# Two product pairs of a step go through a PSUM bank, chunk by chunk, with VectorE doing the low parts

## The diff under test

A third kind, D, is added. VectorE multiplies one chunk of 512 columns into a PSUM bank, ScalarE rounds it from there to SBUF, and VectorE subtracts the rounded part from the bank to get the low part; then the same is done with the second chunk, through the same bank. TensorE makes its six passes for the pair together, five pairs later. D pairs take no slot of the ring of products and no work of GpSimd. Each step with layer 1 has two: pairs 8 and 11. Up to step 23 the counts become 8 P, 7 N and 2 D, from step 24 on 10 P, 5 N and 2 D; several P and N pairs change places. The bank comes from letting the transposed x and the mix factor share one. SPLIT stays at 13 pairs, NATIVE goes from 11 to 8.

```diff
--- before.py
+++ after.py
@@ -44,15 +44,17 @@
 LAST = [max(j for j in range(NP) if g in PAIRS[j][0]) for g in range(NG)]
 
 
+
 GATHER_STEPS = (NBLK - 1) * TPB
-KIND_GATHER = "PNPNN" "PNPNPNPNPNPN"
-KIND_AFTER = "PNPPN" "PPNPPNPPNPPN"
+KIND_GATHER = "PNPNN" "PNPDPNDPNPNP"
+KIND_AFTER = "PNPPN" "PPNDPPDPNPNP"
 KINDS = [KIND_GATHER if s < GATHER_STEPS else KIND_AFTER for s in range(TILES + 1)]
-SPLIT = [j for j in range(NP) if "P" in (KIND_GATHER[j], KIND_AFTER[j])]
+SPLIT = [j for j in range(NP) if {"P", "D"} & {KIND_GATHER[j], KIND_AFTER[j]}]
 NATIVE = [j for j in range(NP) if "N" in (KIND_GATHER[j], KIND_AFTER[j])]
 RING = 6
 PARTS = 5
-LO_LAG = 2
+LO_LAG = {"P": 2, "D": 5}
+BANK_PARTS = 2
 GATHERS_PER_STEP = 7
 ROW_BLOCKS = 2
 LEFTS = 3
@@ -79,6 +81,10 @@
 AT = {sj: n for n, sj in enumerate(ALL)}
 PARTED = [sj for sj in ALL if KINDS[sj[0]][sj[1]] == "P"]
 PART_AT = {sj: n for n, sj in enumerate(PARTED)}
+BANKED = [sj for sj in ALL if KINDS[sj[0]][sj[1]] == "D"]
+BANK_AT = {sj: n for n, sj in enumerate(BANKED)}
+RINGED = [sj for sj in ALL if sj not in BANK_AT]
+RING_AT = {sj: n for n, sj in enumerate(RINGED)}
 WHOLE = [sj for sj in ALL if KINDS[sj[0]][sj[1]] == "N"]
 WHOLE_AT = {sj: n for n, sj in enumerate(WHOLE)}
 
@@ -118,6 +124,8 @@
         prod = sb("prod", [P, RING, 2, COLS], F32)
         prod_hi = sb("prod_hi", [P, PARTS, 2, COLS], F32R)
         prod_lo = sb("prod_lo", [P, PARTS, 2, COLS], F32R)
+        bank_hi = sb("bank_hi", [P, BANK_PARTS, 2, COLS], F32R)
+        bank_lo = sb("bank_lo", [P, BANK_PARTS, 2, COLS], F32R)
         w_full = sb("w_full", [P, len(NATIVE), 2, C], F32)
         w_hi = sb("w_hi", [P, len(SPLIT), 2, C], F32R)
         w_lo = sb("w_lo", [P, len(SPLIT), 2, C], F32R)
@@ -156,7 +164,8 @@
         acc1 = pb("acc1", [P, COLS], F32)
         right = pb("right", [P, BANKS, COLS], F32)
         x_bank = pb("x_bank", [P, COLS], F32)
-        mix_bank = pb("mix_bank", [P, COLS], F32)
+        mix_bank = x_bank
+        p_bank = pb("p_bank", [P, COLS], F32)
 
         ids_in = sem("ids_in")
         gathered = [sem(f"gathered{m}") for m in range(NBLK)]
...
@@ -208,6 +221,14 @@
         W0_DMAS = 2 * sum(2 * b + 1 for b in range(NBX))
         W1_DMAS = NA * NBY
 
+        def wait_made(engine, s, j):
+
+            last = AT[s, j]
+            engine.wait_ge(multiplied, sum(1 for sj in RINGED if AT[sj] <= last))
+            banked = sum(1 for sj in BANKED if AT[sj] <= last)
+            if banked:
+                engine.wait_ge(bank_made, 2 * banked)
+
         def layer_closed(engine, s, layer):
 
             js = range(NP0) if layer == 0 else range(NP0, NP)
@@ -215,6 +236,8 @@
             whole = [j for j in js if KINDS[s][j] == "N"]
             engine.wait_ge(parts_done, PART_AT[s, parted[-1]] + 1)
             engine.wait_ge(whole_done, WHOLE_AT[s, whole[-1]] + 1)
+            if any(KINDS[s][j] == "D" for j in js):
+                engine.wait_ge(banks_done, BANK_AT[s, max(j for j in js if KINDS[s][j] == "D")] + 1)
 
         @block.sync
         def _(sp):
@@ -247,7 +270,7 @@
                 if t >= 1:
                     sp.wait_ge(left_in, 16 * NA * t)
                 if t >= LEFTS:
-                    sp.wait_ge(multiplied, AT[t - LEFTS + 1, NP - 1] + 1)
+                    wait_made(sp, t - LEFTS + 1, NP - 1)
                 for a in range(NA):
                     sp.dma_start(left[:, slot * NA + a, :],
                                  x_dram[slot, U * a:U * (a + 1), :].unsqueeze(0).broadcast_to([V, U, COLS])) \
@@ -266,7 +289,7 @@
             def low(s, j):
                 n = PART_AT[s, j]
                 pool.wait_ge(hi_ready, n + 1)
-                nc.gpsimd.tensor_tensor(prod_lo[:, n % PARTS], prod[:, AT[s, j] % RING],
+                nc.gpsimd.tensor_tensor(prod_lo[:, n % PARTS], prod[:, RING_AT[s, j] % RING],
                                         prod_hi[:, n % PARTS].bitcast(F32), ALU.subtract).then_inc(lo_ready, 1)
 
             pool.wait_ge(ids_in, 16)
@@ -308,8 +331,7 @@
                 if t % TPB == 0:
                     pe.wait_ge(gathered[m], 16 * F)
                 if t >= 1:
-                    pe.wait_ge(x_stored, t)
-                    pe.wait_ge(x_lo, t)
+                    pe.wait_ge(mix_ready, t)
                 for k in range(KT):
                     at = m % ROW_BLOCKS * K + t % TPB * KT + k
                     last = nc.tensor.transpose(x_bank[0:F, k * P:(k + 1) * P], rows[:, :, at], ident[:])
@@ -317,8 +339,7 @@
 
             def make_mix(t):
                 pe.wait_ge(x_lo, t + 1)
-                if t >= 1:
-                    pe.wait_ge(mix_ready, t)
+                pe.wait_ge(x_stored, t + 1)
                 nc.tensor.matmul(mix_bank[:], pick[:, PICK_MIX, :], xs[:], start=True, stop=True) \
                     .then_inc(mix_made, 1)
 
@@ -332,7 +353,7 @@
                     src = ys[:, t % 2, :]
                     used = (t + 1, LAST[g - NGX]) if t + 1 < TILES else (t, LAST[g])
                 if used is not None:
-                    pe.wait_ge(multiplied, AT[used] + 1)
+                    wait_made(pe, *used)
                 nc.tensor.matmul(right[:, g % BANKS, :], pick[:, PICK_RIGHT[RIGHT[g][1]], :], src,
                                  start=True, stop=True).then_inc(right_ready, 1)
 
@@ -345,9 +366,11 @@
                     pe.wait_ge(y_lo, s)
                 if j == NP0 and s >= 2:
                     pe.wait_ge(z_summed, s - 1)
-                slot = AT[s, j] % RING
+                if KINDS[s][j] == "D":
+                    return
+                slot = RING_AT[s, j] % RING
                 if KINDS[s][j] == "N":
-                    pe.wait_ge(multiplied, AT[s, j] + 1)
+                    pe.wait_ge(multiplied, RING_AT[s, j] + 1)
                     n = NATIVE.index(j)
                     final = j == (NP0 - 1, NP - 1)[layer] and not open_parts
                     nc.tensor.matmul(acc, w_full[:, n, 0, :], prod[:, slot, 0, :], start=first, stop=False)
@@ -364,7 +387,19 @@
 
             def low(s, j, closes):
                 acc = (acc0 if j < NP0 else acc1)[:]
-                n, part = SPLIT.index(j), PART_AT[s, j]
+                n = SPLIT.index(j)
+                if KINDS[s][j] == "D":
+                    k = BANK_AT[s, j]
+                    at = k % BANK_PARTS
+                    for e in range(2):
+                        pe.wait_ge(bank_los, 2 * k + e + 1)
+                        nc.tensor.matmul(acc, w_hi[:, n, e, :], bank_hi[:, at, e, :], start=False, stop=False)
+                        nc.tensor.matmul(acc, w_lo[:, n, e, :], bank_hi[:, at, e, :], start=False, stop=False)
+                        last = nc.tensor.matmul(acc, w_hi[:, n, e, :], bank_lo[:, at, e, :], start=False,
+                                                stop=(closes and e == 1))
+                    last.then_inc(banks_done, 1)
+                    return
+                part = PART_AT[s, j]
                 pe.wait_ge(lo_ready, part + 1)
                 nc.tensor.matmul(acc, w_hi[:, n, 0, :], prod_lo[:, part % PARTS, 0, :], start=False, stop=False)
                 nc.tensor.matmul(acc, w_hi[:, n, 1, :], prod_lo[:, part % PARTS, 1, :], start=False, stop=closes) \
@@ -391,13 +426,16 @@
                     if present(s, j):
                         layer = int(j >= NP0)
                         main(s, j, [q for q in late if q[0] == s and (q[1] >= NP0) == layer])
-                        if KINDS[s][j] == "P":
+                        if KINDS[s][j] != "N":
                             late.append((s, j))
-                    while late and (late[0][0] < s and late[0][1] - NP <= j - LO_LAG or
-                                    late[0][0] == s and late[0][1] <= j - LO_LAG):
-                        ls, lj = late.pop(0)
+                    for ls, lj in list(late):
+                        if lj - NP * (s - ls) > j - LO_LAG[KINDS[ls][lj]]:
+                            continue
+                        late.remove((ls, lj))
                         end = NP0 - 1 if lj < NP0 else NP - 1
-                        more = [x for x in range(lj + 1, end + 1) if KINDS[ls][x] == "P"]
+                        more = [q for q in late if q[0] == ls and (q[1] < NP0) == (lj < NP0)] or \
+                            [x for x in range(lj + 1, end + 1) if KINDS[ls][x] != "N" and (ls, x) not in late
+                             and ls == s and x > j]
                         low(ls, lj, not more and (s > ls or j >= end))
             while late:
                 ls, lj = late.pop(0)
...
@@ -465,14 +503,16 @@
             def multiply(s, j):
                 g, a = PAIRS[j]
                 t = s if j < NP0 else s - 1
-                n = AT[s, j]
-                slot = n % RING
                 if j in FIRST:
                     dve.wait_ge(right_ready, group_count(t, max(g)))
+                if KINDS[s][j] == "D":
+                    return
+                n = RING_AT[s, j]
+                slot = n % RING
```

(47 more changed lines are left out.)

## The program it belongs to

```python
e = jnp.stack([tbl_0[ids[:, 0]], ..., tbl_47[ids[:, 47]]], axis=1)      # 512 x 48 x 32
x0 = jnp.transpose(e, (0, 2, 1))
xk = x0
for i, (W, b) in enumerate(((W0, b0), (W1, b1))):
    fv = xk.shape[2]
    cross = jnp.einsum('bkf,bkg->bkfg', x0, xk).reshape(x.shape[0], K, F * fv)
    z = jax.nn.relu(jnp.einsum('bkc,cd->bkd', cross, W) + b)            # d = 128
    if i != 1:
        xk, direct = jnp.split(z, 2, axis=2)
    else:
        direct = z
    results.append(direct)
z = jnp.concatenate(results, axis=2).sum(axis=1)
h = jnp.concatenate([z, dense_ctx], axis=1)
h = jnp.maximum(h @ W_top1 + b_top1, 0.0)
h = jnp.maximum(h @ W_top2 + b_top2, 0.0)
y = h @ W_top3
```

## Where the time went without the edit

| what | value |
|---|---|
| median of 3 runs | 1036.47 us |
| profiled execution, its own time | 1038.11 us |
| its span | 1036.3 us |
| TensorE matmul busy | 947.2 us (91%) |
| VectorE busy | 749.5 us (72%) |
| ScalarE busy | 413.4 us (40%) |
| GpSimd busy | 854.2 us (82%) |
| chain that ended last | PE 90%, POOL 5%, DMA 2%, issue 2% |

### Profiler output for the unedited kernel

One profiled execution on the slowest core, in us unless ns is written; L12 is line 12 of the kernel. 1 busy time (PEld: TensorE's weight loads), 2 busy tenths in 40 slices (PEclk: granted clock), 3 DMA queues, 4 the chain that ended last, 5 costly groups with the idle time before them and its releaser, 6 DMA issues.

```text
span 1036.3 us, 9650 instructions
## 1 busy us (share of the span) xinstructions
PE 947.2 (91%) x3196; PEld 595.4 (57%) x3196; DVE 749.5 (72%) x752; ACT 413.4 (40%) x530; POOL 854.2 (82%) x480
## 2 busy tenths in 40 slices
PE   0016999999999999999999999999999999999989
PEld 0003666666666666666666666666666666666655
DVE  2205887777788887777788877777787888787760
ACT  0402444433443444443343444343345455555432
POOL 6745998888679888888678988888679999999971
PEclk9999999999999999999999999999999999999999
DMA  6223222232122232222112322222112222222000
GB/s 149 43 60 82 70 69 69 70 70 48 39 53 66 69 70 69 70 69 55 41 45 66 70 69 68 70 69 66 35 38 61 65 65 65 65 65 65 1 1 0
DMA packets 44727, 61.62 MB, mean 59 GB/s; under 512 B 9414, under 2 KB 18102, under 8 KB 44679
## 3 DMA queue, kind: packets, MB, share of 16 engines
q1 hardware_dynamic: 34754, 56.16, 21.3%
q0 software_dynamic: 6144, 3.16, 2.3%
q10 hardware_dynamic: 3780, 1.70, 0.7%
HBM read 57.83 MB, written 3.15 MB: 59 GB/s over the span
## 4 chain that ended last, share of the span: by engine, by line
PE 90%; POOL 5%; DMA 2%; issue 2%; SPq 1%; DVE 0%; ACT 0%; DVEq 0%; POOLq 0%; ACTq 0%
PE acc L353 22%; PE acc L354 21%; PE acc L360 13%; PE acc L362 13%; PE acc L370 6%; PE acc L369 6%; PE right L336 6%; POOL rows L262 4%; PE x_bank L315 1%; DMA left<-x_dram 1%; PE mix_bank L322 1%; PE right L410 1%; SPq L252 1%; DMA x_dram<-x_full 0%; DVE prod L493 0%
## 5 line engine op out<-in xcount | busy, mean ns | idle before, releaser
L269 POOL TENSOR_TENSOR prod_lo<-prod,prod_hi 128x1024 fp32r<-128x1024 f32 x282 | 668.4, 2385 | 120.0 <-ACT prod_hi L606 118.2
L493 DVE TENSOR_TENSOR prod<-right,left 128x1024 f32<-128x1024 f32 x512 | 606.7, 1220 | 190.5 <-PE acc L354 135.0
L606 ACT CAST prod_hi<-prod 128x1024 fp32r<-128x1024 f32 x282 | 296.2, 1050 | 533.8 <-DVE prod L493 518.6
L360 PE MATMUL acc<-prod_hi,w_hi 128*128 128x512 f32 x564 | 264.3, 469 | 13.6 <-ACT prod_hi L606 9.7
L353 PE MATMUL acc<-prod,w_full 128*128 128x512 f32 x524 | 270.0, 597 | 0.0
L354 PE MATMUL acc<-prod,w_full 128*128 128x512 f32 x524 | 268.2, 593 | 0.0
L362 PE MATMUL acc<-prod_hi,w_lo 128*128 128x512 f32 x564 | 223.1, 396 | 0.0
L262 POOL DMA_INDIRECT rows<-in_tbl,idx x192 | 185.1, 964 | 37.6 <-issue 28.6
L354 PEld LDWEIGHTS acc<-prod,w_full 128*128 128x128 f32 x524 | 99.7, 190 | 127.5 <-issue 127.5
L360 PEld LDWEIGHTS acc<-prod_hi,w_hi 128*128 128x128 f32 x564 | 107.0, 190 | 68.3 <-issue 35.2
L369 PE MATMUL acc<-prod_lo,w_hi 128*128 128x512 f32 x282 | 137.6, 488 | 0.0
(11 more groups left out here) (55 smaller groups left out, 332.8 us busy)
## 6 DMA issues: line engine op xcount, KB each, us to landing
left<-x_dram SPq DMA_DIRECT2D x192, 256.0 KB
rows<-in_tbl,idx POOLq DMA_INDIRECT x192, 2.4
x_dram<-x_full SPq DMA_DIRECT2D x32, 96.0 KB, 1.9
left<-in_L_rec_W ACTq DMA_DIRECT2D x24, 64.0 KB
prod<-in_L_rec_W SPq DMA_DIRECT2D x18, 64.0 KB
top<-in_W_top SPq DMA_DIRECT2D x1, 512.0 KB, 4.6
left<-in_picks SPq DMA_DIRECT2D x1, 384.0 KB, 3.5
top<-in_W_top SPq DMA_DIRECT2D x1, 256.0 KB, 5.2
```

The costliest lines, as they stand in the source:

```text
L269: nc.gpsimd.tensor_tensor(prod_lo[:, n % PARTS], prod[:, AT[s, j] % RING], prod_hi[:, n % PARTS].bitcast(F32), ALU.subtract).then_inc(lo_r ...
L360: nc.tensor.matmul(acc, w_hi[:, n, e, :], prod_hi[:, part % PARTS, e, :], start=(first and e == 0), stop=False)
L493: nc.vector.tensor_tensor(prod[:, slot], r, two, ALU.mult).then_inc(multiplied, 1)
L606: nc.scalar.copy(prod_hi[:, n % PARTS], prod[:, AT[s, j] % RING]).then_inc(hi_ready, 1)
```

## On the chip

The edit cost 1.4% of the run time.

The changed kernel takes 1050.37 us (median of 4 runs, 1049.43 to 1051.05) against 1036.12 us for the kernel before beside it. The ratio is 1.0136, with a 95% interval of 1.0119 to 1.0154: 1.4% slower, where 1.5% faster was forecast.

A forecast was written before the change was run, and what follows sets the result against it. TensorE was taken as the bound: 15.6 us saved in the gather phase plus 3.1 us in the last 9 steps, 18.7 us, gives 1018 us; some 3 us for VectorE falling behind makes 1021 us, range 1014 to 1038 us.

The forecast's parts named there:

- the sum: TensorE's passes: 15.6 us saved over 23 gather steps plus 3.1 us over the last 9, 18.7 us in all.
- TensorE's saving: On TensorE, native pairs of 1.72 us become banked ones of 1.38 us: two per gather step, one per late step.
- VectorE's added work: On VectorE, one multiply of 1220 ns becomes four instructions near 684 ns per banked pair, 3.0 us more per step.
- The slack: VectorE rises from 23.1 to 26.2 of 28.4 us per step; about 2 us remain for new in-order waits.
- the full ring: VectorE's waits for TensorE, 4.8 us per step, are mostly the ring being full and can absorb 3.0 us.
- The late closing: The second accumulator closes late; VectorE stalling on it or ScalarE over 1.5 us a step beyond slack would slow the kernel.
- the other side: In-order VectorE stalls, becomes the bound at some 30 us per step, kernel ends near 1050 us; slower given 0.17.
- The shared bank: Sharing one bank between x and mix adds only waits that are long satisfied.

## Looking back

### Why the prediction was wrong

The main cause: the change closed a loop of waits that is longer than TensorE's own step. Four PSUM banks hold the replicated right factors. In the changed kernel TensorE refills the fourth of them at pair 14 of a step, but pair 16, the bank's last reader, must be multiplied by VectorE first. VectorE comes to pair 16 in 17.1 us, in order, from the place where it makes the low part of x (14.0 us in the kernel before, from 860.2 to 874.2 us). That place is 2.7 us of ScalarE's work behind TensorE's last low passes of layer 1, and VectorE waits 1.91 us there. TensorE ends those passes 10.3 us after the refill. The loop is 10.3 + 2.7 + 17.1 = 30.1 us, and a late step took 30.2 us where TensorE's passes need 27.7 by the sum. With the refill moved from pair 14 to pair 16 and nothing else changed, the kernel took 1024.49 us instead of 1050.37, ratio 0.9886 to the kernel before.

- **TensorE's saving: right in the gather phase.** Two native pairs of 1.72 us become banked ones of 1.38 us in the gather phase, one in the last. The gather step was to fall from 29.06 to 28.38 us, and with the refill moved it was 28.34. In the last phase 27.70 us was forecast, and with the refill moved it was 28.53. The forecast of 1021 us is near what the same work took with the refill moved (1024.49 us).
- **VectorE's added work: right in size.** 3.0 us per step were forecast from instructions of 684 ns; the new ones took 683 and 692 ns. The Trainium skill, page "SBUF — State Buffer", section "Summary: rules for kernel authors", says that VectorE and GpSimd block each other when VectorE has two inputs in SBUF while GpSimd reads SBUF. The new instructions have one input in PSUM, and the trace agrees with that rule as far as it goes: with GpSimd busy 80% of the span their means were 683 and 692 ns, beside 684 ns for the old subtraction. No run here has VectorE with two SBUF inputs in the steps.
- **The slack: here the prediction failed.** It took VectorE's busy time per step (23.1 of 29.07 us), added 3.0 us, and said that some 2 us per step were left, and that the waits for TensorE were mostly the full ring and could absorb the work. That is an average over a step. In the last phase VectorE's waits of the kernel before were 0.65, 1.23, 1.86 and 1.43 us long, and all but the first lie between pair 16 and pair 8 of the next step. The added work lies between pair 8 and pair 14. There the slack was the distance from the end of pair 16 (874.2 us) to the matmul that needs it (878.0 us in the kernel before): 3.8 us in all. The old step of 28.04 us is 10.2 us from the refill to the x low part, 14.0 us to the end of pair 16, and these 3.8 us. In the changed kernel the first part grew by 2.8 us (to 13.0) and the second by 3.0 us (to 17.1, by the unrounded times): 2.8 + 3.0 - 3.8 = 2.0 us beyond the old step, and the measured step is 2.2 us longer. The waits ahead of the heavy part could not be moved into it, since VectorE may not run ahead there: at pair 5 it waits for the first y bank, at pair 7 for a ring slot, at its x low part for ScalarE.
- **The late closing: named, not priced.** The prediction named it only in its case for the other side. The new patterns end in a split pair instead of a native one, so the second accumulator is closed at pair 1 of the next step instead of pair 0. With pairs 15 and 16 swapped back, and VectorE's work unchanged, the kernel took 1031.14 us, 19 us less. But the order alone cost next to nothing: with it and with both banked pairs made native, the kernel took 1039.49 us, and its late step of 28.37 us was TensorE's own. It takes both, the work and the late start, to make the kernel slower than before. The work alone already takes part of the gain: with the pairs swapped back a late step was 28.82 us, and TensorE still stood 0.92 us ahead of the refill.
- **What waits for the late passes.** By the code two instructions of ScalarE do in the last phase. The ReLU needs the closed accumulator, and the rounding of pair 6, which comes before it, needs the slot of high parts that pair 16 held (there are five). In the gather phase pair 6 is native. So one rounding of 1.05 us less lies ahead of the x low part there, and VectorE waits 0.92 instead of 1.91 us. A sixth slot, which would part the two, was not tried.
- **The work is as necessary as the order.** With each subtraction cut to 32 of 512 columns (183 ns instead of 683) a late step fell from 30.21 to 28.23 us, the whole 2.0 us of VectorE's saving, and the kernel took 1021.94 us.
- **The other side: its numbers came out, in part by luck.** It named 30 us per step and 1050 us, with VectorE as the bound. The last phase took 30.2 us a step, but by a loop and not because VectorE was busy all the time: in four late steps it was busy 100.55 of 120.82 us. And 30 us in every step would have been about 1070 us (an estimate: 29.06 to 30 us in some 23 steps, 28.04 to 30 us in some 8). The total was 1050 us because the gather step took 28.88 us: its loop is 1.3 us shorter (28.8 us), and TensorE's own step is 0.7 us longer there.
- **The shared bank: right.** The kernel with native pairs in place of the banked ones has it too, and its steps are TensorE's own.

The rows of the kernel before on which the slack rests: the refill and the next one on TensorE, the x low part and pairs 15, 16, 0 and 1 on VectorE.

```profile
849.97 0.40 PE L336 MATMUL right<-xs,pick 128*128 128x512 f32 x1
878.01 0.40 PE L336 MATMUL right<-xs,pick 128*128 128x512 f32 x1
...
860.15 0.68 DVE L497 TENSOR_TENSOR xs<-x_bank,xs 48x512 fp32r<-48x512 f32 x1
871.82 4.70 DVE L493 TENSOR_TENSOR prod<-right,left 128x1024 f32<-128x1024 f32 x4
```

The windows of four late steps, in the kernel before:

```profile
840.10:952.20 112.10, 112.10 (x413) 76.02 (x412) 90.71 (x89) 58.89 (x69) 103.78 (x45) 1.00 0.24 60
```

And in the changed kernel:

```profile
842.08:962.90 120.82, 112.59 (x421) 76.83 (x420) 100.55 (x112) 63.27 (x80) 94.56 (x41) 1.00 0.22 56
```

The columns are the stretch, its length, then busy time of TensorE, its weight loads, VectorE, ScalarE and GpSimd. No engine is full in the second: TensorE stands for 8.2 us of four steps and VectorE for 20.3 us. That is the mark of a loop through several engines; a single bound would show one of them near 100%.

What stays open is the last 0.8 us of a late step (28.53 against 27.70 us with the refill moved). TensorE waits 0.61 us there for ScalarE's rounding of pair 12. In ScalarE's order that rounding stands behind a ReLU and behind the rounding of the second banked pair's first chunk, for which ScalarE itself waits 1.56 us for VectorE. With the subtractions cut short this last wait was 1.06 us, and TensorE's wait of 0.61 us was gone although the ReLU was still there. So it goes with VectorE's lateness; what the ReLU alone costs was not tried.

### What to carry to other kernels

When work moves to an engine with slack on average, look for the slack between the two points where the other engines meet it: how long before its need is each of its results ready, in the part of the step where the work is put? A wait that costs nothing now (here the 3.8 us between pair 16 and the bank's refill, or the closing of an accumulator) is a budget that order, placement and added work all spend together. If afterwards no engine is full, add up the stretches between the waits until they return to where they began; the sum is the step, and moving one wait, here by two pairs, can give back the whole change.

### What the runs showed of the hardware

Nothing unexpected in durations: VectorE's multiply from PSUM and SBUF into PSUM took 692 ns for 512 columns, 9 ns more than its subtraction of the same size into SBUF (683 ns), and the granted clock stayed at 1.00 in the windows from 200 to 800 us and in the late steps although TensorE stood for up to 1.5 us at a time. Of the program rather than the hardware, it was new how exactly a loop passes changes on: 2.0 us of work taken off VectorE shortened a step by 1.98 us, and a reduction of 1.1 us that had been free made its step 1.0 us longer when it lay on the loop.
